# The attention mask written by ScalarE instead of multiplied in by TensorE, and unread products in TensorE's ramp

## The diff under test

The two banks of the turned scores are each written once at the start by a product with `start=True` (`primed`). From then on ScalarE copies the mask block from SBUF into the bank two slots ahead (`seed`), and the turned product adds to what stands there. The mask product and its weight load are gone. In TensorE's prologue, products into an unused bank whose result nobody reads (`keep_clock`) stand between the real ones, and 16 such products stand at the end of TensorE's part of the stage before. The fill of the stack's rows with -1 moves from VectorE to GpSimd, behind its first split of x, and TensorE waits for the fills only before its eighth product of scores in the prologue.

```diff
@@ edge_attention, end of TensorE's part
                 staggered(pe, ((1, to_sources), (2, output)))
+                for _ in range(16):
+                    pe.matmul(ps[:, 0], w_s[:, 0, 2], scatter[:, 0], start=True, stop=True)
@@ self_attention, gpsimd start
-                for n in range(3):
-                    split(0, n)
+                split(0, 0)
+                wait_apart(pool, x_lo, 0, 0)
+                pool.memset(f(stack[96:98, :, :, 1]), -1.0).then_inc(filled, 1)
+                pool.wait_ge(filled, 2)
+                split(0, 1)
+                split(0, 2)
@@ scalar
+            def seed(g, t):
+
+                wait(act, exp_done, g, t - 2)
+                act.copy(ps[:, T + t % 2], f(mask_t[:, t % C])).then_inc(seeded.sem, 1)
+
...
                 act.copy(ident_r[:], ident[:]).then_inc(identity, 1)
+                act.wait_ge(primed, 1)
+                seed(0, 0)
+                seed(0, 1)
                 turned_x(0, 0)
...
             def slot(g, t, inside):
                 if inside(t):
                     exponent(g, t)
+                if inside(t + 2):
+                    seed(g, t + 2)
@@ vector start
-                dve.memset(v_w[:, :, :, :, DH], 1.0)
-                dve.memset(f(stack[96:98, :, :, 1]), -1.0).then_inc(filled, 1)
+                dve.memset(v_w[:, :, :, :, DH], 1.0).then_inc(filled, 1)
@@ tensor
-                wait(pe, exp_done, g, t - 2)
+                wait(pe, seeded, g, t)
                 j, h = m // HEADS % BODY, m % HEADS
                 pe.matmul(ps[:, T + t % 2], stack[:, j, h, 1, c * P:(c + 1) * P], stack[:, j, h, 0],
-                          start=True, stop=False)
-                pe.matmul(ps[:, T + t % 2], ident_r[:], mask_t[:, c], start=False, stop=True).then_inc(t_ready.sem, 1)
+                          start=False, stop=True, skip_group_check=True).then_inc(t_ready.sem, 1)
...
+            def keep_clock(count):
+
+                for _ in range(count):
+                    pe.matmul(ps[:, O], ident_r[:], mask_t[:, 0], start=True, stop=True)
+
             def start():
                 credit(pe, s_ready, xt_ready, qk_ready, v_ready, t_ready, o_ready, row_ready)
                 pe.wait_ge(identity, 1)
-                pe.wait_ge(filled, 1)
-
+                for bank in range(T, T + 2):
+                    last = pe.matmul(ps[:, bank], ident_r[:], mask_t[:, 0], start=True, stop=True)
+                last.then_inc(primed, 1)
+                keep_clock(8)
                 turn_x(0, 0)
+                keep_clock(5)
                 q(0, 0)
+                keep_clock(5)
                 k(0, 0)
+                keep_clock(5)
                 v(0, 0, 0)
+                keep_clock(2)
                 turn_x(0, 1, 1)
+                keep_clock(5)
                 q(0, 1)
+                keep_clock(3)
                 scores(0, 0)
                 scores(0, 1)
                 k(0, 1)
+                keep_clock(3)
                 scores(0, 2)
                 turn_x(0, 2)
+                keep_clock(3)
                 scores(0, 3)
                 scores(0, 4)
                 low_row(0, 0)
                 q(0, 2)
+                keep_clock(3)
                 scores(0, 5)
                 scores(0, 6)
                 k(0, 2)
+                keep_clock(3)
+                pe.wait_ge(filled, 2)
                 scores(0, 7)
```

More of the change, by code:

```diff
@@ L1544, in self_attention @@
         stacked = [count(f"stacked{m}", 16 * 3) for m in range(BHD)]
-        s_ready, masked_done, t_ready, exp_done = (count(n, BT) for n in ("s_ready", "masked_done", "t_ready", "exp_done"))
+        s_ready, masked_done, seeded, t_ready, exp_done = (count(n, BT) for n in (
+            "s_ready", "masked_done", "seeded", "t_ready", "exp_done"))
         low_hi, low_lo, row_ready, row_done, o_ready, rec_done, o_done = (count(n, BHD) for n in (
             "low_hi", "low_lo", "row_ready", "row_done", "o_ready", "rec_done", "o_done"))
-        filled, identity, stored = sem("t_filled"), sem("t_identity"), sem("t_stored")
+        filled, identity, primed, stored = sem("t_filled"), sem("t_identity"), sem("t_primed"), sem("t_stored")
         BODIES = BATCH // BODY
@@ L1672, in start @@
             def start():
-                credit(act, exp_done, xt_hi, qk_hi, v_done, row_done)
+                credit(act, exp_done, seeded, xt_hi, qk_hi, v_done, row_done)
                 act.copy(ident_r[:], ident[:]).then_inc(identity, 1)
+                act.wait_ge(primed, 1)
+                seed(0, 0)
+                seed(0, 1)
                 turned_x(0, 0)
```

## The computation

```python
def _L3_gnn_ref(h, W, adj):
    Bn, Nn, _ = h.shape
    qkv = h @ W
    qkv = qkv.reshape(Bn, Nn, 3, H, HEAD_DIM).transpose(2, 0, 3, 1, 4)   # H = 4, HEAD_DIM = 32
    q, k, v = (qkv[0], qkv[1], qkv[2])
    mask = jnp.where(adj == 0, -jnp.inf, 0.0)
    scores = jnp.einsum('bhid,bhjd->bhij', q, k) / np.sqrt(HEAD_DIM) + mask
    attn = jax.nn.softmax(scores, axis=-1)
    out = jnp.einsum('bhij,bhjd->bhid', attn, v)
    return out.transpose(0, 2, 1, 3).reshape(Bn, Nn, OUT_DIM)
...
x = _layernorm(x + _L2_gnn_ref(x, L2_gnn_W_lin, L2_gnn_W_val, L2_gnn_a, L2_gnn_W_out, adj, L2_gnn_src, L2_gnn_dst), axis=-1)
x = _layernorm(x + _L3_gnn_ref(x, L3_gnn_W, adj), axis=-1)
```

## Where the time went without the edit

| what | before |
|---|---|
| time, median of 3 | 1566.33 us (1566.16 to 1567.53) |
| profiled execution, its time | 1567.29 us |
| profiled execution, its span | 1565.5 us |
| TensorE busy, whole span | 1384.6 us (88%) |
| VectorE busy, whole span | 897.4 us (57%) |
| ScalarE busy, whole span | 580.0 us (37%) |
| 1000 to 1100 us: TensorE busy, granted clock | 70.24 us, 0.65 |
| 1200 to 1300 us: TensorE busy, granted clock | 100.00 us, 1.00 |
| 1200 to 1300 us: VectorE, ScalarE, GpSimd busy | 58.62, 46.18, 13.05 us |

### Its profile

One profiled execution on the slowest core, in us unless ns is written; L12 is line 12 of the kernel. 1 busy time (PEld: TensorE's weight loads), 2 busy tenths in 40 slices (PEclk: granted clock), 3 DMA queues, 4 the chain that ended last, 5 costly groups with the idle time before them and its releaser, 6 DMA issues. The chain is left out here.

```text
span 1565.5 us, 25727 instructions
## 1 busy us (share of the span) xinstructions
PE 1384.6 (88%) x8096; PEld 1228.0 (78%) x8096; DVE 897.4 (57%) x2586; ACT 580.0 (37%) x1079; POOL 283.1 (18%) x333
## 2 busy tenths in 40 slices
PE   5799999996979979989979297757999999999997
PEld 3688889894859969869869276645999999999997
DVE  6713443434466766766767754974555565565553
ACT  2211112020265356456366133212444444444442
POOL 0053243313010110110100321440111111111001
PEclk9899999998799989989999588856999999999998
DMA  6010000002000000000000300004232222222310
GB/s 173 0 35 21 7 20 13 13 0 83 4 1 1 1 0 0 0 0 0 0 1 1 103 1 0 1 0 95 54 70 58 57 64 67 57 64 57 69 35 14
DMA packets 39353, 48.45 MB, mean 31 GB/s; under 512 B 5494, under 2 KB 23420, under 8 KB 39036
## 3 DMA queue, kind: packets, MB, share of 16 engines
q1 hardware_dynamic: 39292, 47.69, 12.2%
HBM read 18.31 MB, written 4.19 MB: 14 GB/s over the span
## 5 line engine op out<-in xcount | busy, mean ns | idle before, releaser
L1818 PEld LDWEIGHTS t_banks<-t_v,t_prob 128*128 128x128 f32 x2048 | 269.5, 192 | 21.9
L1704 DVE CUSTOM_DVE_ANT_0 t_masked<-t_banks,t_mask 128x512 f32<-128x512 f32 x256 | 176.2, 690 | 135.9 <-PE t_banks L1788 135.9
L1818 PE MATMUL t_banks<-t_v,t_prob 128*128 128x33 f32 x2048 | 250.4, 267 | 0.0
L1643 ACT ACTIVATE t_prob<-t_banks 128x512 f32<-128x512 f32 x256 | 153.1, 598 | 187.0 <-PE t_banks L1807 186.9
L876 ACT ACTIVATE d_gates<-d_banks,d_gate_bias 128x256 f32<-128x256 f32 (+2 forms) x312 | 158.9, 566 | 27.8 <-PE d_banks L98 23.2
L96 PE MATMUL d_banks<-d_h_split,d_wih_split 128*128 128x256 f32 (+2 forms) x312 | 105.9, 339 | 23.1 <-DVE d_h_split L927 18.4
L1805 PE MATMUL t_banks<-t_stack 98*128 98x512 f32 x256 | 117.3, 458 | 0.3 <-ACT t_stack L1670 0.3
L134 POOL TENSOR_SCALAR ln_var_eps<-ln_mean_var 128x4 f32<-128x4 f32 x48 | 12.9, 269 | 511.5 <-DVE ln_mean_var L126 511.5
L98 PE MATMUL d_banks<-d_h_split,d_wih_split 128*128 128x256 f32 (+2 forms) x312 | 103.9, 333 | 0.0
L97 PE MATMUL d_banks<-d_h_split,d_wih_split 128*128 128x256 f32 (+2 forms) x312 | 103.7, 332 | 0.0
L1788 PE MATMUL t_banks<-t_stack 96*128 96x512 f32 x256 | 103.3, 406 | 0.0
(11 more groups left out here) (347 smaller groups left out, 3365.8 us busy)
## 6 DMA issues: line engine op xcount, KB each, us to landing
t_stack<-t_qk SPq DMA_DIRECT2D x192, 128.0 KB, 2.4
x_all<-in_x SPq DMA_DIRECT2D x16, 256.0 KB, 5.1
xt<-in_xT SPq DMA_DIRECT2D x16, 256.0 KB, 2.6
out<-x_all SPq DMA_DIRECT2D x16, 256.0 KB, 2.3
s_adjt<-in_adjT SPq DMA_DIRECT2D x1, 1024.0 KB, 5.9
s_adj<-in_adj SPq DMA_DIRECT2D x1, 1024.0 KB, 8.1
d_at<-in_adjT SPq DMA_DIRECT2D x1, 1024.0 KB, 5.3
d_wih<-in_WihT SPq DMA_DIRECT2D x1, 1024.0 KB, 5.2
```

The lines of the kernel that those rows point to most:

```text
L1643: act.activation(prob[:, m % 4, c], ps[:, T + t % 2], ACT.Exp, scale=-1.0).then_inc(exp_done.sem, 1)
L1704: dve.tensor_tensor_reduce(masked[:, t % 2], ps[:, S + t % 2], mask[:, c], 1.0, -BIG, ALU.add, ALU.min, low[:, m % 4, c:c + 1]).then_inc(m ...
L1818: last = pe.matmul(ps[:, O + m % 2, q * (DH + 1):(q + 1) * (DH + 1)], prob[:, m % 4, c, q * P:(q + 1) * P], v_w[:, j, c, h], start=c == 0, ...
```

## Expected

TensorE was taken to set the pace, with ScalarE becoming level at 26.1 us a batch. Saving 54 us over 16 batches and 6 us in the ramp gave 1566.3 - 54 - 6 = 1506 us, 8 in 10 between 1493 and 1526.

## Timing with the edit

Run time went up by 18.5%.

The changed kernel takes 1856.22 us (median of 4, 1854.97 to 1857.74) against 1566.93 us for the kernel before on the same chip: ratio 1.1845, 95% interval 1.1825 to 1.1866. It is 289 us slower, where 60 us faster had been forecast.

The account below looks back on a forecast made before the run.

Parts of the forecast that it names:

- The step that failed: Attention stage: without the mask product, 0.24 us per slot, TensorE's need per batch falls by 3.8 us to 26.1 us.
- the forecast with stalls: Attention stage: 26.6 us a batch, including 0.5 us for TensorE and ScalarE waiting for each other at times.
- The other side: Attention stage: ScalarE bounds at over 30 us a batch, TensorE's gaps lower its clock; 1577 us; chance of slower 0.04.
- ScalarE level with TensorE: Attention stage: with the new copies and their waits ScalarE needs 26.1 us a batch, going from spare to co-bound.
- wait 0.15 us for the exponential ahead of it: ScalarE in each slot: the copy's own wait, taken from VectorE, adds 16 x 0.15 = 2.4 us a batch.
- The ramp: Start of the attention stage: no wait for VectorE's fill, and unread products holding the clock up, save 6 us.
- the 50 that the prediction said: Start of the attention stage: the first 50 us are a ramp at about half clock.
- The products at the end of the stage before: End of the stage before attention: the 16 fillers should hide behind its last normalisation.

## Review

### Why the prediction was wrong

**The main cause: TensorE's clock.** Without the mask product TensorE runs the attention stage at half clock, although from 1081 us on it is never idle. A batch of 16 slots (a slot is one 128 x 512 block of scores) takes 49.28 us at 1.2 GHz; before it took 29.96 us at 2.4 GHz. Over all slots: from the first turned product to the end the kernel before took 1565.5 - 1084.10 = 481 us and the changed one 1853.9 - 1073.98 = 780 us, 299 us more; the ramp, the start of the stage up to that product, gave 10 us back, and the difference of the two spans is 288 us. That the missing product is the cause, and not something that came with it, is shown from four sides. With the mask product back and the ramp's part kept, the kernel took 1557.57 us. With the ramp's part taken out and the copies kept, 1867.45 us. With ScalarE still writing the mask and a product that nobody reads in each slot, 1561.43 us, clock 1.00. With neither product nor copy, 1833.79 us, clock 0.50 from about 1111 us.

**The step that failed** was the sum "TensorE's need per batch falls by 16 x 0.24 = 3.8 us to 26.1 us". It priced the remaining work at the clock that the kernel before had been granted, as if that were a property of the stage. The runs show that it hung on the mix of work, of which the removed product was a part: without it a batch took 49.28 us. The price of 0.24 us itself was right: while the clock was held (in a kernel with unread products in the first 32 slots only), a batch took 26.27 us, 3.69 us less than before (16 x 0.24 is 3.84), and the forecast with stalls was 26.6. Had the clock been held throughout, the time would be about 1566.9 - 16 x 3.69 - 9.2 = 1499 us, an estimate from these runs; no run held it so.

**The other side was named, but with the wrong mechanism and size.** The prediction let the clock fall only if ScalarE became the bound and TensorE had gaps, and priced that at 1577 us. The trace bears out a part of this: the changed kernel's clock fell at about 1079 us, right after TensorE had waited 1.15 us for ScalarE's copy of the row values; with the mask product back and the mask copies out that wait took 0.4 us. But from 1081 us on the half clock stayed with no wait at all, and waits for the copies are not needed for the fall: without the copies it came at about 1111 us, and after unread products in the first 32 slots at about 1241 us, both times in work without a gap. ScalarE was never the bound. What a half clock costs could have been read from the kernel before: the turning products took 1.94 us at half clock and 0.92 us at full.

**ScalarE level with TensorE: wrong, and harmless.** The copy was said to wait 0.15 us for the exponential ahead of it, a figure taken from a wait of VectorE for itself. In the changed kernel it starts 0.03 us after that exponential ends. While the clock was held without an unread product, at 26.27 us a batch, ScalarE was busy for 21.76 of 25 us and TensorE for 25 without a wait: ScalarE was close to the bound, but was not it.

**The ramp: nearly right.** The forecast was 6 us, and with that part alone 9.2 us were measured. It consists of two things that no run took apart: the unread products, and the moved fill, for which TensorE had waited in the kernel before (its first turning products started at 1051.04 us, right after the fill, and at about 1048.7 us in the changed kernel). The kernel before was at half clock from the stage's start at 1047 us to about 1086 us, 39 us and not the 50 that the prediction said. The unread products did not hold the clock in every run: in the kernel with unread products of half the width it stood at 0.50 from 1045 to 1051 us and from 1072 to 1075 us. The products at the end of the stage before hid, as was said: they took from 1037.98 to 1043.46 us, while GpSimd and VectorE were still at the last normalisation, which ended at 1044.78 us.

**Busy was not enough.** In the kernel before the clock rose at about 1086 us, in a stretch (1081 to 1087 us) in which TensorE was busy for 5.29 of 6 us. In the changed one it stayed at 0.50 with TensorE busy for 100 of each 100 us from 1100 to 1800 us, and after unread products in the first 32 slots it fell in the middle of 100 us without a gap. The Trainium skill, page "TensorE: Matmul & The Clock Gate", Part 1, says that the gate follows how busy the engine has been recently and that "the default state is throttled, and activity releases the throttle". The rise in the kernel before agrees with that. By the advice on idle gaps in the same page of the Trainium skill, section "Why this matters for your kernels", a stage without gaps would be safe at 2.4 GHz. The trace does not agree, and the measurement decides: a busy share of 100% in the profile neither brought this clock back nor kept it.

**What stays open.** What sets the moment of the fall in a mix that holds the clock for a while: it came at about 1079 us in the changed kernel, at about 1111 us without any mask, and at about 1241 us after a denser start. The number of wide products beside the eight narrow ones (33 columns each) goes with it: with three of 512 columns in a slot, or two and one of 256, the clock held; with two it held for up to about 100 us and then fell; with one, in the last eight slots of the kernel with unread products of half the width, it fell after about 7 us. But each product comes with its weight load, and no run changed one without the other. A denser ordering of the same work wasn't tried.

### What to carry to other kernels

Taking a product off TensorE changes its mix of work, and with it perhaps the clock: this stage ran at half clock while it showed as 100% busy. So when pricing a saving on TensorE, price it a second time at half clock, and read the granted clock of the new trace before anything else. If the clock is lost, give back a part of what was taken as a product that nobody reads: here 256 columns per slot turned 1856 us into 1535 us, 2.1% less than before (95% interval 1.8 to 2.3%), where giving back all 512 left 0.4% (0.3 to 0.6%). Of either, the ramp's part alone gives 0.6% (0.4 to 0.8%).

### What the hardware showed that was not expected

- The half clock can last to the end of a launch under full load: 764 us of the changed kernel, from 1081 us to TensorE's last product, without a wait and at clock 0.50.
- The same mix of work ran at full clock for about 100 us when it was entered densely, and then dropped without any gap. Two executions of that kernel took 1729 us, two 1746 us. With only one wide product per slot, at the end of the kernel with unread products of half the width, the clock dropped after about 7 us.
- ScalarE's copy of 512 columns from SBUF into a bank took 0.59 us, as its copies out of a bank, and its wait for the instruction just ahead of it on the same engine cost 0.03 us; VectorE's in the same profile cost 0.15 us.
- TensorE adding to banks that ScalarE writes costs neither of them anything that shows: with both in each slot, and an unread product in the place of the mask product, a batch took 29.96 us, as before.
